# Expert routing in two parts, roots on ScalarE, three blocks moved into the end of the scan phase

### What is the reference?

```python
h = h + _L1_attn_ref(_layernorm(h), ...)         # conv + Mamba scan, gate, out, layernorm
h = h + _L1_ffn_ref(_layernorm(h), ...)          # the experts:

# _L1_ffn_ref, hidden = _layernorm(h):
residual = hidden
x = _layernorm(hidden, ln_gamma, ln_beta)        # (8192, 192)
probs = softmax(x @ router_w)                    # 8 experts
topw, topi = top_k(probs, 2)
topw = topw / sum(topw)
out = sum over the 2 experts of topw * (silu(x @ w1[e]) @ w2[e])   # 192 -> 768 -> 192
return residual + out
```

### What does the change do?

- The inverse square roots of the routing's layernorms move from GpSimd (pow) to ScalarE, as exp(-0.5 ln(v)); the two VectorE operations that prepared the variances go, since Ln takes scale and bias.
- Routing of a block is split into pick_first, pick_second and slots_dve. The slot numbers of block i-1 are computed between the two parts of block i, and TensorE computes the logits of block i+1 ahead of the positions of block i.
- Blocks 0, 1 and 2 (and the front of 3) are interleaved by hand, on each engine, with the last block's chain at the end of the scan phase. The routing constants are loaded once the last state product has been made; w2 is still loaded after the chain.
- The first scatters (block 0) stand ahead of the last root of the scan phase in GpSimd's list.

```diff
-        NG = 22
+        NG, TAILS = 18, 4
         SEL_STEP = 14
         gsteps = event("routing_steps", NG)
+        gtail = event("slot_steps", TAILS)
...
-            sp.wait_ge(tail_o.sem, tail_o.at(NB - 1))
+            sp.wait_ge(dbx.sem, dbx.at(NB - 1))
             sp.sem_inc(s_alone, 1)
             for dst, name in ((rout, "router"), (tri, "tri"), (below, "below"), (allones, "allones"),
                               (tokno, "tokno"), (run, "first_slots"), (caps, "first_slots"), (padrow, "padrow"), (blockno, "blockno")):
                 sp.dma_start(dst, d[name]).then_inc(s_wd, 16)
+            sp.wait_ge(tail_o.sem, tail_o.at(NB - 1))
+            sp.sem_inc(s_alone, 1)
...
-        def root_d(gp, i, p):
-            gp.wait_ge(pv_d.sem, pv_d.at(i))
-            nc.gpsimd.tensor_tensor(rsD[p], pvD, exps_half[:, 0:8].rearrange("p (a b) -> p a b", a=2),
-                                    ALU.pow).then_inc(rs_d.sem, 1)
-
         def send_slots(gp, i, j):
 
-            gp.wait_ge(gsteps.sem, gsteps.at(i))
+            gp.wait_ge(gtail.sem, gtail.at(i))
             gp.sem_inc(s_alone, 1)
...
+            send_slots(gp, 0, 0)
             root_o(gp, NB - 1)
-
-            for i in (0, 1):
-                root_d(gp, i, i)
-            with gp.Fori(0, NB // SENDS - 1) as q:
+            for j in range(1, SENDS):
+                send_slots(gp, j, j)
+            with gp.Fori(1, NB // SENDS) as q:
                 for j in range(SENDS):
-                    root_d(gp, SENDS * q + j + 2, j % 2)
                     send_slots(gp, SENDS * q + j, j)
...
-            for m in range(KT):
-                mamba_out(pe, NB - 1, 1, m, False)
-            for m in range(KT):
-                gate_pe(pe, NB - 1, m)
+            router_T_pe(pe, 0, 0)
+            mamba_out(pe, NB - 1, 1, 0, False)
+            pe.wait_ge(s_wd, 16 * 9)
+            logits_pe(pe, 0)
+            mamba_out(pe, NB - 1, 1, 1, False)
+            router_T_pe(pe, 1, 1)
+            gate_pe(pe, NB - 1, 0)
+            logits_pe(pe, 1)
+            gate_pe(pe, NB - 1, 1)
+            positions_pe(pe, 0)
+            router_T_pe(pe, 2, 2)
             out_pe(pe, NB - 1, False)
-
-            pe.wait_ge(s_wd, 16 * 9)
-            router_T_pe(pe, 0, 0)
-            logits_pe(pe, 0)
-            with pe.Fori(0, NB // SENDS - 1) as q:
+            logits_pe(pe, 2)
+            positions_pe(pe, 1)
+            router_T_pe(pe, 3, 3)
+            logits_pe(pe, 3)
+            positions_pe(pe, 2)
+            router_T_pe(pe, 4, 0)
+            logits_pe(pe, 4)
+            positions_pe(pe, 3)
+            with pe.Fori(1, NB // SENDS - 1) as q:
                 for j in range(SENDS):
                     router_T_pe(pe, SENDS * q + j + 1, (j + 1) % SENDS)
+                    logits_pe(pe, SENDS * q + j + 1)
                     positions_pe(pe, SENDS * q + j)
-                    logits_pe(pe, SENDS * q + j + 1)
...
+        def root_act(act, i, p):
+
+            act.wait_ge(mv_d.sem, mv_d.at(i))
+            act.wait_ge(rs_d.sem, rs_d.at(i - 1))
+            nc.scalar.activation(pvD[:, 0, :], mvD[p][:, :, 1], ACT.Ln, bias=eps1)
+            nc.scalar.activation(pvD[:, 1, :], mvD[p][:, :, 1], ACT.Ln, bias=eps2, scale=1.0 + EPS)\
+                .then_inc(pv_d.sem, 1)
+            act.wait_ge(pv_d.sem, pv_d.at(i))
+            act.wait_ge(coef_d.sem, coef_d.at(i - 2))
+            nc.scalar.activation(rsD[p], pvD, ACT.Exp, scale=-0.5).then_inc(rs_d.sem, 1)
...
+            root_act(act, 0, 0)
+            root_act(act, 1, 1)
+            rows_act(act, 0, 0)
+            mo_act(act, NB - 1, 0)
+            probs_act(act, 0)
+            mo_act(act, NB - 1, 1)
+            rows_act(act, 1, 1)
+            root_act(act, 2, 0)
+            gate_act(act, NB - 1, 0, False)
+            gate_act(act, NB - 1, 1, False)
             tanh_act(act, NB - 1)
             half_act(act, NB - 1)
+            exp_ln_table(act)
+            probs_act(act, 1)
+            rows_act(act, 2, 2)
+            root_act(act, 3, 1)
             var_o_act(act, NB - 1)
+            probs_act(act, 2)
             nb_o_act(act, NB - 1)
             onorm_act(act, NB - 1)
-
-            rows_act(act, 0, 0)
-            with act.Fori(0, NB // SENDS - 1) as q:
+            rows_act(act, 3, 3)
+            root_act(act, 4, 0)
+            probs_act(act, 3)
+            rows_act(act, 4, 0)
+            root_act(act, 5, 1)
+            with act.Fori(1, NB // SENDS - 1) as q:
                 for j in range(SENDS):
                     probs_act(act, SENDS * q + j)
                     rows_act(act, SENDS * q + j + 1, (j + 1) % SENDS)
+                    root_act(act, SENDS * q + j + 2, j % 2)
...
-            dve.wait_ge(mv_d.sem, mv_d.at(i))
-            dve.wait_ge(rs_d.sem, rs_d.at(i - 1))
-            V.tensor_scalar(pvD[:, 0, :], mvD[p][:, :, 1], EPS, None, ALU.add)
-            V.tensor_scalar(pvD[:, 1, :], mvD[p][:, :, 1], 1.0 + EPS, EPS * EPS, ALU.mult, ALU.add)\
-                .then_inc(pv_d.sem, 1)
...
+        def pick_first(dve, i, j, more=True, q=None):
+
+            step = stepper(dve, gsteps, i, [0])
             dve.wait_ge(lg_ready.sem, lg_ready.at(i))
             step(V.tensor_copy(lg, ps[:, 2, 0:TPB * EXP].rearrange("p (t e) -> p t e", t=TPB)))
             step(V.tensor_reduce(lmax, lg, AX.X, ALU.max))
             step(V.tensor_tensor(lg, lg, lmax.unsqueeze(2).broadcast_to([P, TPB, EXP]), ALU.subtract))
-            if more >= 1:
+            if more:
                 xn_d_dve(dve, i + 1, (j + 1) % 2, (j + 1) % SENDS, q)
+
+        def pick_second(dve, i, j, more=True):
+
+            n = [3]
+            step = stepper(dve, gsteps, i, n)
             dve.wait_ge(gexp.sem, gexp.at(i))
...
             assert n[0] == SEL_STEP
-            if more >= 2:
+            if more:
                 stats_d(dve, i + 2, j % 2)
...
+        def slots_dve(dve, i, j):
+
+            n = [0]
+            step = stepper(dve, gtail, i, n)
             dve.wait_ge(pos_ready.sem, pos_ready.at(i))
             step(V.tensor_tensor(pos, ps[:, 3, 0:TPB * EXP].rearrange("p (t e) -> p t e", t=TPB),
                                  run.unsqueeze(1).broadcast_to([P, TPB, EXP]), ALU.add))
...
+            stats_d(dve, 0, 0)
+            stats_d(dve, 1, 1)
             y_dve(dve, NB - 1, 1, 2)
+            xn_d_dve(dve, 0, 0, 0)
+            V.memset(sel5[:, TPB:TPB + 1, :], 0.0)
+            dve.wait_ge(s_wd, 16 * 9)
+            pick_first(dve, 0, 0)
+            pick_second(dve, 0, 0)
+            pick_first(dve, 1, 1)
+            diff_dve(dve, NB - 1)
+            slots_dve(dve, 0, 0)
             fuse_dve(dve, NB - 1)
+            pick_second(dve, 1, 1)
             out_dve(dve, NB - 1, False)
             var_o_dve(dve, NB - 1)
+            pick_first(dve, 2, 2)
+            slots_dve(dve, 1, 1)
+            pick_second(dve, 2, 2)
             tail_dve(dve, NB - 1)
-
-            dve.wait_ge(tail_o.sem, tail_o.at(NB - 1))
-            V.memset(sel5[:, TPB:TPB + 1, :], 0.0)
-            stats_d(dve, 0, 0)
-            stats_d(dve, 1, 1)
-            xn_d_dve(dve, 0, 0, 0)
-            dve.wait_ge(s_wd, 16 * 9)
-            for j in range(SENDS):
-                gating_dve(dve, j, j, q=1 if j + 1 == SENDS else None)
+            pick_first(dve, 3, 3, q=1)
+            slots_dve(dve, 2, 2)
+            pick_second(dve, 3, 3)
             with dve.Fori(1, NB // SENDS - 1) as q:
                 for j in range(SENDS):
-                    gating_dve(dve, SENDS * q + j, j, q=q + (j + 1) // SENDS)
+                    pick_first(dve, SENDS * q + j, j, q=q + (j + 1) // SENDS)
+                    slots_dve(dve, SENDS * q + j - 1, (j - 1) % SENDS)
+                    pick_second(dve, SENDS * q + j, j)
```

More of the change, by code:

```diff
@@ L479, in build @@
         mv_d = event("mean_var_d")
-        pv_d = event("var_eps_d")
+        pv_d = event("log_var_d")
         rs_d = event("rstd_d")
@@ L905, in _ @@
             yz_gp(gp, NB - 1, 1, 1)
+            send_slots(gp, 0, 0)
             root_o(gp, NB - 1)
-            for i in (0, 1):
-                root_d(gp, i, i)
-            with gp.Fori(0, NB // SENDS - 1) as q:
+            for j in range(1, SENDS):
+                send_slots(gp, j, j)
+            with gp.Fori(1, NB // SENDS) as q:
                 for j in range(SENDS):
-                    root_d(gp, SENDS * q + j + 2, j % 2)
                     send_slots(gp, SENDS * q + j, j)
-            for j in range(SENDS):
-                if j + 2 < SENDS:
-                    root_d(gp, NB - SENDS + j + 2, j % 2)
-                send_slots(gp, NB - SENDS + j, j)
             gp.wait_ge(res_out.sem, res_out.at(NB - 1))
@@ L949, in positions_pe @@
             pe.wait_ge(gsteps.sem, gsteps.at(i, SEL_STEP))
-            pe.wait_ge(gsteps.sem, gsteps.at(i - 1))
+            pe.wait_ge(gtail.sem, gtail.at(i - 1))
             nc.tensor.matmul(ps[:, 3, 0:(TPB + 1) * EXP], below, sel5.rearrange("p t e -> p (t e)"),
```

(56 more changed lines are left out.)

### Where does the old version spend its time?

How to read it: one execution, slowest core, us unless ns; L and a number is a source line. 1 busy time by engine, 2 the same in 40 slices (tenths; PEclk the granted TensorE clock), 3 DMA queues, 4 the chain that set the end, 5 groups by cost and what they waited for, 6 DMA issues and landing times. The chain is left out here.

```text
span 3227.9 us, 48915 instructions
## 1 busy us (share of the span) xinstructions
PE 2738.2 (85%) x13980; PEld 1691.2 (52%) x13981; DVE 1874.9 (58%) x3023; ACT 1603.9 (50%) x3533; POOL 1763.7 (55%) x1031
## 2 busy tenths in 40 slices
PE   4579999966889889888889888986666599999998
PEld 3457777742223323323333332331265599999998
DVE  2322233224999999999999999999577411111111
ACT  1212332224777777777777777776333233332332
POOL 5401111105677888888888887788367433333333
PEclk9869999987889889889889889988755699999999
DMA  4310000002323223333322333322033577777775
GB/s 120 96 40 10 15 15 15 10 15 100 122 101 116 95 92 111 111 112 111 103 89 96 112 111 111 109 99 95 7 141 101 142 160 164 161 163 164 160 163 114
DMA packets 169127, 320.36 MB, mean 99 GB/s; under 512 B 27716, under 2 KB 108189, under 8 KB 168774
## 3 DMA queue, kind: packets, MB, share of 16 engines
q1 hardware_dynamic: 140230, 286.95, 29.8%
q0 software_dynamic: 28800, 32.40, 6.0%
HBM read 247.28 MB, written 59.49 MB: 95 GB/s over the span
## 5 line engine op out<-in xcount | busy, mean ns | idle before, releaser
L1959 DVE TENSOR_TENSOR_SCAN ps<-ps,arena 128x1024 f32<-128x1024 f32 x384 | 878.2, 2287 | 90.7 <-ACT ps L1499 74.0
L803 POOL TENSOR_TENSOR arena<-arena 128x1024 f32<-128x1024 f32 x336 | 785.8, 2358 | 59.4 <-PE ps L1294 27.8
L1499 ACT ACTIVATE ps<-arena,nega 128x255 f32<-128x255 f32 x1536 | 634.4, 458 | 3.6 <-DMA arena<-dt_scratch 3.6
L1967 DVE TENSOR_TENSOR arena<-ps,arena 128x1024 f32<-128x1024 f32 x384 | 469.3, 1222 | 11.2
L739 POOL DMA_INDIRECT out_dram<-arena x136 | 212.0, 1559 | 465.7 <-DVE arena L2004 334.6
L976 PE MATMUL ps<-arena 96*128 96x128 f32 x3264 | 388.7, 276 | 0.0
L976 PEld LDWEIGHTS ps<-arena 96*128 96x128 f32 x3264 | 384.5, 193 | 0.0
L1294 PE MATMUL ps<-arena,fold 128*32 128x256 f32 x3072 | 266.2, 433 | 130.0 <-DVE arena L1967 127.9
L1234 PE MATMUL ps<-arena,wconv 128*96 128x512 f32 (+1 forms) x704 | 360.6, 643 | 2.3 <-ACT arena L1598 2.3
L2004 DVE TENSOR_SCALAR arena<-ps,arena 128x192 f32<-128x192 f32 x136 | 56.8, 418 | 512.8 <-PE ps L992 512.8
L1441 ACT ACTIVATE arena<-ps 128x768 f32<-128x768 f32 x136 | 110.2, 810 | 454.4 <-PE ps L976 454.4
(11 more groups left out here) (262 smaller groups left out, 3975.4 us busy)
## 6 DMA issues: line engine op xcount, KB each, us to landing
arena<-w_dram SPq DMA_DIRECT2D x136, 576.0 KB, 4.9
arena<-dt_scratch SPq DMA_DIRECT2D x96, 512.0 KB, 3.9
arena<-u_scratch SPq DMA_DIRECT2D x96, 512.0 KB, 5.1
arena<-bc_scratch SPq DMA_DIRECT2D x120, 256.0 KB, 3.6
arena<-slots_scratch SPq DMA_DIRECT2D x136, 97.0 KB, 3.5
dt_scratch<-arena SPq DMA_DIRECT2D x96, 128.0 KB
u_scratch<-arena SPq DMA_DIRECT2D x96, 128.0 KB
out_dram<-H SPq DMA_DIRECT2D x16, 384.0 KB, 2.6
```

What stands on the lines that cost most here:

```text
L803: nc.gpsimd.tensor_tensor(quarters(hb[k % HRING]), quarters(ub[q % 2]), state_row(Bb[j][m], k), ALU.mult)\
L1499: last = nc.scalar.activation(quarter(buf, s)[:, 1:SEQ], quarter(dtb[q % 2], s)[:, 1:SEQ], ACT.Exp, scale=nega[:, c:c + 1])
L1959: V.tensor_tensor_scan(out=da, data0=da, data1=buf, initial=0.0, op0=ALU.mult, op1=ALU.add).then_inc(scan.sem, 1)
L1967: V.tensor_tensor(quarters(hb[k % HRING]), quarters(decay_buf(k)), state_row(Cb[j][k % GROUPS], k), ALU.mult).then_inc(hc.sem, 1)
```

### How long did it take before?

| what | value |
|---|---|
| median of 3 runs | 3234.18 us |
| profiled execution, its own time | 3229.97 us |
| profiled execution, span | 3227.9 us |
| granted TensorE clock, mean over the span | 0.889 |
| granted clock, 2347.4 to 2526.0 us (routing) | 0.50 |
| granted clock, 2547 to 3227 us (experts) | 0.99 |
| TensorE busy in routing / experts | 114.79 of 178.6 / 662.96 of 680 us |
| VectorE busy in routing | 134.72 of 178.6 us |
| ScalarE busy in routing | 62.28 of 178.6 us |
| GpSimd busy in routing | 134.37 of 178.6 us |

### Faster or slower?

Run time went down by 1.5%.

The changed kernel takes 3184.37 us, the median of 4 runs (3182.02 to 3185.68), against 3233.18 us before (4 runs). The ratio is 0.9849, 95% interval 0.9837 to 0.9862: 48.8 us faster, 4.8 us more than the 44 us forecast.

What follows compares the result with a forecast made beforehand. GpSimd's eight scatters, 10.2 us per block, were to bound routing: 2355 + 5 + 14 x 10.2 = 2503 against 2546.8, 44 us earlier, experts unchanged. Predicted 3190 us, range 3176 to 3208.

Steps and rivals of the forecast that it cites:

- the 44 us forecast: End of routing's last scatter: 2503 against 2546.8 us, 44 us earlier, with the expert phase unchanged.
- GpSimd's eight scatters set the period, 10.2 us: Routing stage after the change: with the pow gone, GpSimd's eight scatters per block, 10.2 us, set the period.
- The loop through VectorE was about as long: Routing before the change: the VectorE loop about equals GpSimd's 11.8 us per block, VectorE waiting 1.69 us for logits.
- The new turn of VectorE: Routing per block: 9.7 to 10.2 us, from 11.8 less the 1.69 us wait and the two variance operations.
- It takes the logits out from behind the positions: Routing on TensorE: the logits matmuls (3.56 us) no longer stand behind the positions, removing VectorE's 1.69 us wait.
- The chain stretches by about 20 us: End of the scan phase: interleaved routing work lengthens the last chain by about 20 us, to end near 2355.
- Block 0 sent and block 1 ready to be, from there 14 blocks: Routing at the chain's end near 2355: GpSimd then has 14 blocks left, 2355 + 5 + 14 x 10.2 = 2503.
- The way to the other side: In-order queues couple chain and routing: chain grows 50 us, period stays 11.9 us, about 3240 us; chance of slower 0.03.

### Why was the prediction right, and where it was off?

The outcome has two causes of similar size, and both were forecast. Routing needs 10.21 us per block and not 11.77 us, and three of its blocks run in the waits of the scan phase's last chain. With the chain put back undisturbed and everything else kept, the kernel took 3212.5 us against 3231.8 us before, so the shorter period is about 20 of the 49 us and the interleaved start about 28 (3212.5 less 3184.4).

- **"GpSimd's eight scatters set the period, 10.2 us": right.** The changed stage runs 14 blocks in 142.9 us (one stall of 4.0 us left out), 10.21 us each, a scatter every 1.27 us. With the pow put back among the scatters of ten blocks, at a harmless place, the kernel took 3203.2 us and a block 11.86 us: the pow adds its own 1.67 us, as it must where GpSimd is the limit.
- **"The loop through VectorE was about as long": right, and shown.** With the roots alone moved to ScalarE the kernel took 3231.9 us (ratio 1.0001), and GpSimd waited 1.7 us per block for slot numbers. Two limits lay at about 11.8 us, and relieving GpSimd alone was worth nothing. The new turn of VectorE, forecast at 9.7 to 10.2 us, is 9.73 us.
- **"It takes the logits out from behind the positions": right, but incomplete.** The prediction did not say that this works only with VectorE's list split. With the roots on ScalarE and TensorE's order changed, but VectorE's list kept whole, the kernel took 3245.2 us, slower than before: VectorE waited 2.7 us per block for the positions.
- **"The chain stretches by about 20 us": the term that was mis-sized.** From the last scan product to the last addition it is 44.5 us before and 54.5 us after, 10.1 us more. The output projection starts 4.4 us later, VectorE reaches its result about 0.8 us late, and the last three additions wait 4.9 us behind the second part of block 2. The first scatter of block 2 came 3.9 us behind the last addition, where the prediction allowed 5 us. So the first of the last 14 blocks was sent 58.4 us behind the last scan product, where the prediction had 70 us (2360 less 2290). The 30 us of VectorE work of the interleaved blocks went mostly into gaps: VectorE was busy for 10.2 of 44.5 us in that chain, and now for 40.2 of 54.5 us. The chain before, then after, in the columns us, then busy us of PE, PEld, DVE, ACT, POOL:

```profile
2289.98:2334.45 44.47, 22.33 (x56) 10.12 (x54) 10.19 (x20) 9.93 (x18) 5.59 (x4) 0.74 0.00 0
```

```profile
2296.81:2351.34 54.53, 42.91 (x184) 30.83 (x182) 40.18 (x164) 30.55 (x65) 21.25 (x19) 0.76 0.08 27
```

- **"Block 0 sent and block 1 ready to be, from there 14 blocks": a miscount that came out right by luck.** With one block sent, 15 are left, and 2360 + 15 x 10.2 = 2513 us would have been a gain of 34 us and not 44 us. In the changed kernel block 1 was sent from 2342.8 to 2352.5 us, nearly all of it ahead of the end of the chain at 2351.3 us, so 14 blocks were left after all; the prediction gave no reason why they would be.
- **Missed: a stall of 4.0 us.** The 4.6 MB load of w2 starts right behind the chain in both kernels. In the changed one, scatters are in flight then, and the rows of block 5, normalised in the turn of block 4, need the buffer that block 1's scatters still hold: VectorE waits 4.7 us and GpSimd 4.0 us more than its gap. With the load issued behind the output of block 7 the kernel took 3183.9 us, and the stall had moved with it.
- The two misses in size, the chain and the stall, have opposite signs. 11.6 us earlier less 4.0 us is 7.6 us, and the 44 us forecast would be 51.6; in the profiled executions the stage between the scan and the experts became 51.4 us shorter. The medians show 48.8 us. Where the other 2.6 us went is not shown; the four executions of each kernel lie 2.6 and 3.7 us apart.
- **The way to the other side** (table loads in every block, coupled queues, a period that stays) did not happen as the kernel was built. ScalarE has no table load in the routing blocks: Ln, Exp, Identity and Copy run there back to back. Switching to tanh and back costs one load of 1.28 us each, inside the chain. The Trainium skill, ScalarE activation tables: per-element evaluation and per-set limits, section What a function is on this engine, says that two functions in different sets are one load of 1283 ns apart and that two in one set need no switch; this trace agrees. Coupled queues were a real danger, though. With the pow standing in GpSimd's list behind all eight scatters of an earlier block, the kernel took 3235.0 us: root, rows, slot numbers and scatters closed a loop of 15.07 us. With the same pow three scatters earlier the loop was gone (3203.2 us). So the two-part order needs the root off the end of the scatters; ScalarE, whose list does not hold them, gives that and the 1.67 us as well.

### What carries over to other kernels?

When an engine is saturated and the period equals its list, measure the dependent loop through the other engines too: here both were about 11.8 us. With the roots alone moved nothing was gained (3231.9 us), and with the two-part order but the pow still on GpSimd a block took 11.86 us at the better place of the pow and 15.07 us at the worse. Before splitting a stage into two parts, follow each small operation that sits behind bulk work in an in-order list, because the split can close a loop through it. A serial chain with mostly idle engines can take in blocks of the next stage for a fraction of their length (here 10 us of stretch for three blocks), but look at which bulk transfer then runs beside the new work.

### What did the runs show of the hardware?

- **Indirect scatters beside a bulk load.** A scatter of 128 rows landed 2.5 us after its issue in quiet stretches, and 12.5 us in the median beside the 4.6 MB load when that was issued later (the load itself took 16.3 us). The Trainium skill, DMA: Bandwidth & Descriptors, in its section on queues, rings and completion order, says that each DMA engine takes turns between the queues that have work, a whole packet at a time. The traces agree in that both queues moved data at the same time: in the changed kernel, between 2356 and 2362 us, inside the load, the queue of the scatters moved 0.18 MB beside 2.43 MB of the other. The size of a turn is not shown.
- **An indirect DMA of 128 rows kept GpSimd busy for 0.96 us, with a gap of 0.30 us before the next, beside the load too.** There most scatters still followed each other in 1.26 to 1.27 us until the slot numbers were missing.
- **The granted clock stayed at 0.50 (1.2 GHz) through the steady part of routing**, though TensorE's busy time rose from 70.9 to 83.8 of 113 us. In the changed kernel it cost nothing there, since GpSimd waited for nothing.
- **The blocks in the chain found the higher clock.** Between 2310 and 2320 us of the changed kernel the granted clock was 1.00 (2.4 GHz), and the logits of block 1 took 1.85 us; in the steady part, at 0.50, they take 3.58 us. From 2330 us on it was 0.50.

```profile
2310.00:2320.00 10.00, 9.94 (x43) 5.51 (x43) 8.71 (x41) 5.92 (x13) 0.00 (x0) 1.00 0.01 2
```

```profile
2316.98 1.85 PE L935 MATMUL ps<-arena 96*128 96x8 f32 x16
```
